# A six-stage transformer decoder on one core: expert rows fetched and results scattered block by block, and the first cross attention rewritten

### What does this kernel compute?

```python
def _L0_xattn_ref(x1, x2, x3, W1, b1, W2, b2, W3, b3):     # x2 = x, x3 = context (4, 1024, 256)
    v1 = x1 @ W1.T + b1                                     # (1024, 256)
    scores = jnp.einsum('nld,sd->nls', x2, v1) * N_BATCH ** (-0.5)
    attn = jax.nn.softmax(scores, axis=-1)
    v5 = jnp.einsum('nls,nsd->nld', attn, x3)
    v6 = v5 @ W2.T + b2
    v7 = v6 @ W3.T + b3
    return v7

def _moe(x, router_w, w1, b1, w2, b2, gamma, beta):         # layer 0: 8 experts, layer 1: 4, no inner norm
    gate_vals, gate_idx = jax.lax.top_k(x_flat @ router_w, 2)
    gate_w = jax.nn.softmax(gate_vals, axis=-1)
    h = gelu(einsum('nd,edf->enf', x_flat, w1) + b1)        # 256 -> 1024
    out = einsum('enf,efd->end', h, w2) + b2                # 1024 -> 256
    expert_out = layernorm(x_flat + out) * gamma + beta
    y = einsum('end,ne->nd', expert_out, gates)             # gates: gate_w at the two chosen experts, 0 elsewhere
```

### What does the change do?

In the first cross attention the loop over batches is unrolled and overlapped: the next batch's x is turned while this one's tiles run, and one batch's output step comes after the next batch's first tile. The scores are made from x and v1 each split into a high and a low fp32r part, in three products; the weighted sum is taken once a batch, transposed; W2 and W3 are multiplied into one matrix beforehand, and the division by the softmax sum moves behind it.

In the mixtures x is written to device memory by four plain transfers at the router's start, ahead of its weights. The router makes, for each tile of 128 slots, the list of the tokens in it and the list of the rows that its results go to, from comparisons (VectorE, GpSimd) and 32 matmuls. GpSimd then fetches each block's rows by two indirect transfers, two blocks ahead, and scatters its results by two more. After the last block eight plain transfers bring the results. The loops over blocks and batches are unrolled in the program. The zeroing of the slots is dropped.

```diff
@@ l0_cross_attention
...
+            TERMS = ((HI, LO), (LO, HI), (HI, HI))
...
+            def scores(n):
+                b, t = divmod(n, TC)
+                if t == 0:
+                    pe.wait_ge(x_low, KC * b + KC)
+                if n == 0:
+                    pe.wait_ge(v1_low, 4)
+                if n >= 2:
+                    pe.wait_ge(e_ready, n - 1)
+                for s in range(2):
+                    for j, (kc, (i, k)) in enumerate(itertools.product(range(KC), TERMS)):
+                        m = pe.matmul(bank[:, 2 * (n % 2) + s, :], XS[:, b % 2, i, kc, t * P:t * P + P],
+                                      VS[:, k, kc, s * 512:s * 512 + 512], start=(j == 0), stop=(j == 5))
+                m.then_inc(s_ready, 1)
...
+            def weighted(b):
+                pe.wait_ge(ctx_loaded[b], 16)
+                if b + 1 < B:
+                    pe.wait_ge(x_low, KC * (b + 1) + KC)
+                elif b >= 1:
+                    pe.wait_ge(ln.sum_ready, TC * b)
+                pe.wait_ge(et0_kept, TC * b + TC)
+                pe.wait_ge(et1_kept, TC * b + TC)
+                for e in range(KC):
+                    for k in range(NS):
+                        i = pe.matmul(bank[:, 6 + e, :], ctx[:, b * NS + k, e * P:e * P + P], ET[:, b % 2, k, :],
+                                      start=(k == 0), stop=(k == NS - 1))
+                    i.then_inc(o_ready, 1)
+
+            def project_out(b):
+                pe.wait_ge(oT_ready, KC * b + KC)
+                for t in range(TC):
+                    for kc in range(KC):
+                        i = pe.matmul(bank[:, 6 + t // 2, D * (t % 2):D * (t % 2) + D], oT[:, kc, t * P:t * P + P], w23[:, kc, :],
+                                      start=(kc == 0), stop=(kc == KC - 1))
+                    i.then_inc(out_ready, 1)
...
+            for n in range(NT0):
+                b, t = divmod(n, TC)
+                turn(n)
+                if t == 0 and b >= 1:
+                    project_out(b - 1)
+                if t == 1 and b + 1 < B:
+                    turn_x(b + 1)
+                if n + 2 < NT0:
+                    scores(n + 2)
+                if t == 3:
+                    weighted(b)
+            project_out(B - 1)
@@ Slots
+    def tiles(self, pool):
+
+        pool.wait_ge(self.past_ready, 1)
+        pool.wait_ge(self.numbers, 1)
+        NL = self.lists
+        past = self.past_edge[:, :, :].rearrange("p (k n) j -> p k n j", k=2)
+        for k in range(2):
+            pool.tensor_tensor(self.in_tile[:, k, :, :], past[:, k, :, 0:NL], past[:, k, :, 1:NL + 1], ALU.subtract).then_inc(self.in_tile_ready, 1)
+            pool.wait_ge(self.in_tile_ready, k + 1)
+            pool.tensor_tensor(self.token_in_tile[:, k, :, :], self.in_tile[:, k, :, :], self.token[:, :, None].to_broadcast([P, NT, NL]),
+                               ALU.mult).then_inc(self.token_ready, 1)
+
+    def gather_lists(self, g, pe):
+
+        NL = self.lists
+        for k in range(2):
+            pe.wait_ge(self.in_row_ready, k + 1)
+            pe.wait_ge(self.token_ready, k + 1)
+            for n in range(NT):
+                i = pe.matmul(g.bank[:, 3, 64 * k:64 * k + NL], self.in_row[:, k, n, :], self.token_in_tile[:, k, n, :],
+                              start=(n == 0), stop=(n == NT - 1))
+        i.then_inc(self.listed, 1)
...
-        step(dve.tensor_copy(self.routing.slot[:, :, :], self.slot_f[:, :, :]))
+        NL = self.lists
+        slot = self.slot_f[:, :, :].rearrange("p k n -> p (k n)")
+        dve.tensor_tensor(self.past_edge[:, :, :], slot[:, :, None].to_broadcast([P, 2 * NT, NL + 1]),
+                          self.edge[:, None, :].to_broadcast([P, 2 * NT, NL + 1]), ALU.is_ge).then_inc(self.past_ready, 1)
+        dve.wait_ge(self.past_ready, 1)
+        dve.tensor_reduce(self.tile[:, :], self.past_edge[:, :, 1:NL + 1], AX.X, ALU.add).then_inc(self.row_ready, 1)
+        dve.wait_ge(self.row_ready, 1)
+        dve.scalar_tensor_tensor(out=self.row[:, :], in0=self.tile[:, :], scalar=-float(P), in1=slot, op0=ALU.mult,
+                                 op1=ALU.add).then_inc(self.row_ready, 1)
+        dve.wait_ge(self.row_ready, 2)
+        for k in range(2):
+            dve.tensor_tensor(self.in_row[:, k, :, :], self.row[:, k * NT:k * NT + NT, None].to_broadcast([P, NT, P]),
+                              self.lane[:, None, :].to_broadcast([P, NT, P]), ALU.is_equal).then_inc(self.in_row_ready, 1)
+        dve.wait_ge(self.listed, 1)
+        first, second = g.bank[:, 3, 0:NL], g.bank[:, 3, 64:64 + NL]
+        step(dve.tensor_scalar(self.second[:, :], second, 0.5, float(B * L), ALU.is_ge, ALU.mult))
+        step(dve.tensor_copy(self.found[:, :], first))
+        step(dve.tensor_tensor(self.found[:, :], self.found[:, :], second, ALU.add))
+        step(dve.tensor_scalar(self.routing.source[:, :], self.found[:, :], -1.0, 0.0, ALU.add, ALU.max))
+        step(dve.tensor_scalar(self.free[:, :], self.found[:, :], 0.5, None, ALU.is_lt))
+        step(dve.tensor_tensor(self.free[:, :], self.free[:, :], self.unused, ALU.mult))
+        step(dve.tensor_tensor(self.found[:, :], self.found[:, :], self.second[:, :], ALU.add))
+        step(dve.tensor_tensor(self.found[:, :], self.found[:, :], self.free[:, :], ALU.add))
+        step(dve.tensor_scalar(self.routing.target[:, :], self.found[:, :], -1.0, None, ALU.add))
@@ both routers, ahead of the loads of the router's weights on the same queue
+def write_rows(g, sp):
+    for b in range(B):
+        sp.dma_start(g.x_rows[b * L:b * L + L, :].rearrange("(t p) d -> p t d", p=P),
+                     g.X[:, b * TC:b * TC + TC, :]).then_inc(g.x_rows_written, 16)
@@ experts
         def each_block(engine, body):
 
-            assert NB % 2 == 1
-            with engine.Fori(0, NB // 2) as pair:
-                body(pair, 0, False)
-                body(pair, 1, False)
-            body(NB // 2, 0, True)
+            for n in range(NB):
+                body(n // 2, n % 2, n == NB - 1)
...
+            for b in range(B):
+                for k in range(2):
+                    sp.dma_start(fetched[:, b * TC:b * TC + TC, k, :],
+                                 g.y_rows[k * B * L + b * L:k * B * L + b * L + L, :].rearrange("(t p) d -> p t d", p=P)).then_inc(results_fetched[b], 16)
...
-            pool.wait_ge(g.slots_zeroed, 16)
-            for n in range(NT):
-                for k in range(2):
-                    pool.indirect_dma_start(g.x_slots[0:NB * BLOCK, :], bass.IndirectOffsetOnAxis(ap=routing.slot[:, k, n:n + 1], axis=0),
-                                            X[:, n, :], None).then_inc(sent, 16)
-            pool.wait_ge(sent, 16 * 2 * NT)
+            def gather(n):
+                u = n % 2
+                if n >= 2:
+                    pool.wait_ge(turned, n - 1)
+                for t in range(BC):
+                    pool.indirect_dma_start(xs[:, u, t, :], None, g.x_rows[:, :],
+                                            bass.IndirectOffsetOnAxis(ap=routing.source[:, BC * n + t:BC * n + t + 1], axis=0)).then_inc(x_loaded[u], 16)
+
+            def scatter(n):
+                u = n % 2
+                for t in range(BC):
+                    pool.wait_ge(o_ready, BC * n + t + 1)
+                    pool.indirect_dma_start(g.y_rows[:, :], bass.IndirectOffsetOnAxis(ap=routing.target[:, BC * n + t:BC * n + t + 1], axis=0),
+                                            o[:, u, t, :], None).then_inc(stored[u], 16)
+
+            pool.wait_ge(g.x_rows_written, 16 * B * (layer + 1))
+            gather(0)
+            gather(1)
...
+                if n + 2 < NB:
+                    pool.wait_ge(xb_ready, BC * (n + 1))
+                    gather(n + 2)
...
+            for n in range(NB):
+                if normed:
+                    body(n // 2, n % 2, n == NB - 1)
+                elif n + 2 < NB:
+                    gather(n + 2)
+                scatter(n)
...
-                for t in range(TC):
-                    for k in range(2):
-                        n = b * TC + t
-                        pool.indirect_dma_start(fetched[:, n, k, :], None, g.y_slots[0:NB * BLOCK, :],
-                                                bass.IndirectOffsetOnAxis(ap=routing.slot[:, k, n:n + 1], axis=0)).then_inc(results_fetched[b], 16)
```

More of the change, by code:

```diff
@@ L719, in l0_cross_attention @@
+        VS = sb("VS", [P, 2, KC, SC], F32R)
+        XS = sb("XS", [P, 2, 2, KC, L], F32R)
+        xb = sb("xb", [P, 2, TC, D])
+        mx, nm = sb("mx", [P, 2 * TC]), sb("nm", [P, 2 * TC])
+        sums, rsum = sb("sums", [P, 2 * TC]), sb("rsum", [P, 2 * TC])
         E = sb("E", [P, 2, SC])
[L720 to L723, removed]
+        ET = sb("ET", [P, 2, NS, L])
+        oT = sb("oT", [P, KC, L])
@@ L752, in _ @@
-            with pool.Fori(0, B) as b:
+            pool.wait_ge(b23_ready, 1)
+            for b in range(B):
+                if b >= 2:
```

(160 more changed lines are left out.)

337 lines of the change are left out of this document (106 added, 231 removed).

### What does the profiler show before the change?

How to read it: one execution, slowest core, us unless ns; L and a number is a source line. 1 busy time by engine, 2 the same in 40 slices (tenths; PEclk the granted TensorE clock), 3 DMA queues, 4 the chain that set the end, 5 groups by cost and what they waited for, 6 DMA issues and landing times. The chain is left out here.

```text
span 3332.1 us, 48123 instructions
## 1 busy us (share of the span) xinstructions
PE 2748.4 (82%) x17408; PEld 1836.3 (55%) x17408; DVE 1729.5 (52%) x3026; ACT 1435.6 (43%) x2619; POOL 1161.7 (35%) x741
## 2 busy tenths in 40 slices
PE   7999998788299954888886989988988998847992
PEld 5666665455299942454554545544544554427992
DVE  3454445233266544666664676566567657522333
ACT  5867667221044412555552444334334433213440
POOL 3656555100412241111111554544445545221004
PEclk9999999899599976998987999999998999868996
DMA  4000000200377845442501000000000000024662
GB/s 149 1 1 1 1 1 1 74 0 0 117 215 234 233 123 115 79 71 58 97 5 56 10 10 20 10 7 20 10 7 17 7 8 6 7 85 158 200 221 91
DMA packets 170787, 210.57 MB, mean 63 GB/s; under 512 B 29552, under 2 KB 139120, under 8 KB 170608
## 3 DMA queue, kind: packets, MB, share of 16 engines
q1 hardware_dynamic: 162528, 191.08, 20.7%
q0 software_dynamic: 6144, 16.79, 1.5%
q10 hardware_dynamic: 1936, 0.30, 0.1%
HBM read 166.96 MB, written 38.01 MB: 62 GB/s over the span
## 5 line engine op out<-in xcount | busy, mean ns | idle before, releaser
L2435 POOL TENSOR_TENSOR c_es<-c_es,c_E 128x1024 f32<-128x1024 f32 x186 | 443.0, 2381 | 321.6 <-ACT c_E L2521 307.6
L2619 DVE TENSOR_REDUCE c_half_max<-bank 128x2 f32<-128x1024 f32 x256 | 312.1, 1219 | 184.1 <-PE bank L2805 183.1
L1470 ACT ACTIVATE e_hT<-bank,e_b1s 128x256 f32<-128x256 f32 x336 | 159.4, 474 | 361.2 <-PE bank L1496 361.2
L2521 ACT ACTIVATE c_E<-bank 128x1024 f32<-128x1024 f32 x256 | 248.7, 1022 | 132.9 <-PE bank L2831 132.9
L1506 PE MATMUL bank<-e_w2s,e_hT 128*128 128x256 f32 x1344 | 303.5, 379 | 0.0
L2844 PE MATMUL bank<-c_E,c_V 128*64 128x512 f32 x1024 | 275.9, 664 | 0.0
L1506 PEld LDWEIGHTS bank<-e_w2s,e_hT 128*128 128x128 f32 x1344 | 249.2, 190 | 30.4
L2831 PE MATMUL bank<-c_q_split,c_k_split 64*128 64x512 f32 x1536 | 220.9, 392 | 0.0
L1571 DVE TENSOR_TENSOR e_w1l<-e_w1s,e_w1h 128x2048 fp32r<-128x2048 f32 x42 | 96.3, 2292 | 238.1 <-ACT e_w1h L1462 238.1
L2805 PE MATMUL bank<-c_k_split,c_q_split 64*128 64x512 f32 x512 | 122.5, 470 | 103.7 <-DVE c_half_max L2619 92.3
L1837 POOL TENSOR_TENSOR t_A<-t_keys_r,t_wT 128x512 f32<-128x512 f32 x64 | 65.4, 1055 | 398.4 <-ACT t_wT L1913 398.4
(11 more groups left out here) (343 smaller groups left out, 5834.3 us busy)
## 6 DMA issues: line engine op xcount, KB each, us to landing
e_w1s<-in_dram SPq DMA_DIRECT2D x42, 1024.0 KB, 5.1
e_w2s<-in_dram SPq DMA_DIRECT2D x42, 1024.0 KB, 6.2
e_row<-in_dram SPq DMA_DIRECT2D x88, 128.0 KB, 5.2
e_xs<-x_slots SPq DMA_DIRECT2D x42, 256.0 KB, 3.8
y_slots<-e_o SPq DMA_DIRECT2D x42, 256.0 KB, 5.9
t_QS<-t_parts SPq DMA_DIRECT2D x64, 128.0 KB, 4.8
t_KS<-t_parts SPq DMA_DIRECT2D x64, 128.0 KB, 6.5
c_w_raw<-in_dram SPq DMA_DIRECT2D x64, 128.0 KB, 2.3
```

Source lines behind the costliest of these rows:

```text
L1470: act.activation(hT[:, f, :], h_bank(f), ACT.Gelu, bias=b1s[:, u, f:f + 1]).then_inc(hT_ready, 1)
L2435: pool.tensor_tensor(into, into, chunk, ALU.add).then_inc(es_ready, 1)
L2521: act.activation(E[:, m % ER, :, :], src, ACT.Exp).then_inc(e_ready, 1)
L2619: dve.tensor_reduce(half_max[:, u % 4, :], bank[:, 4:6, :], AX.X, ALU.max, negate=True).then_inc(half_ready, 1)
```

### How long did it take before?

| | before |
|---|---|
| time, median of 3 runs | 3334.12 us (3326.76 to 3335.62) |
| the profiled execution: time, span | 3333.78 us, 3332.1 us |
| mean granted TensorE clock of it | 0.912 |
| TensorE busy | 2748.4 us (82%) |
| VectorE, ScalarE, GpSimd busy | 1729.5, 1435.6, 1161.7 us |
| first cross attention, from its first load to the next stage's first instruction | 612.97 to 830.51 us |
| experts of layer 0, first scatter to the last norm's rstd | 859.20 to 1268.01 us |
| experts of layer 1, first scatter to the end | 2971.54 to 3332.1 us |

### What did the forecast say?

The prediction took TensorE to bound the first cross attention's batches and the expert blocks, and VectorE the part behind the last block. 3334 - 43 (cross attention) - 60 (both mixtures) = 3231 us, range 3192 to 3268.

### What happened to the run time?

Faster: a run takes 2.8% less time than it did.

| | before | changed |
|---|---|---|
| first comparison: time, median | 3330.48 us (4 runs) | 3233.92 us (4 runs, 3228.81 to 3250.46) |
| ratio, 95% interval | | 0.9718 (0.9679 to 0.9756) |
| second comparison, another occasion: median | 3331.2 us (9 runs) | 3245.92 us (5 runs, 3235.68 to 3250.22) |
| ratio, 95% interval | | 0.9741 (0.9717 to 0.9764) |
| profiled execution: time, span | 3333.78 us, 3332.1 us | 3228.81 us, 3227.1 us |

The kernel is 2.6 to 2.8% faster, by 85 us in one comparison and 97 us in the other. The first profiled execution of the changed kernel is the shortest of its nine, so the difference of the two profiled spans overstates the gain; the reading goes by stages.

A forecast was written before the change was run, and what follows sets the result against it.

The forecast's parts named there:

- The cross attention: First cross attention: overlapped batches, split scores and merged W2 and W3 give 35 to 36 us a batch, about 43 us gained.
- The start of the experts: Mixtures, before the first expert matmul: fetching two tiles' rows fits beneath the first weights, so about 38 us go.
- The router: Mixtures' routers: pay about 14 us for comparisons, matmuls and short steps, and about 7 us for weights queued behind x.
- The lists: Router: comparisons at the 2,048-element split's speed (2.29 us), two rounds of matmuls and nine short steps, about 14 us.
- The weights' place in the queue: Router: its weights now queue behind 2 MB of x, costing about 7 us.
- Layer 0 like layer 1: Mixtures: layer 0 was taken to gain as much as layer 1, 60 us in all.
- Blocks at 13.0 us: Expert blocks of the mixtures: they stay at TensorE's 13.0 us each.
- strongest way to the other side: Expert blocks: two gathers and two scatters stretch each by 3 us over 42 blocks, adding 126 us; slower had chance 0.05.
- Behind the last block: Mixtures' end: 59.6 us from first fetch to end become bound by VectorE's adding and norms, some 13 us shorter.

### Why the prediction's total was right and two of its terms were not

The main cause of the gain is the first cross attention: 217.2 us became 166.5 us, and with that function alone changed the kernel took 3281.38 us, 47.7 us less than the kernel before beside it. The two mixtures give the rest: with them alone changed it took 3295.96 us, 33.1 us less. The prediction was 3231 us; the first comparison gave 3233.92 us and a second one 3245.92 us, both inside its 3192 to 3268. That the first came within 3 us of the forecast is luck: the cross attention gave more than forecast, the mixtures less, and stages that the change does not touch happened to be short (2216 us in the profiled execution, 2233.5 in the kernel before).

- **The cross attention, forecast 43 us less.** Measured 50.7 us between its norms. The forecast said that a batch took 46.8 us because nothing of it started before the last one's output step, and it also counted scores in split products and W2 and W3 merged. All three are there, and TensorE bounds the batch, busy 33.2 us of 33.4. But that wait was the smaller part: TensorE had been busy 41.4 of the 46.8 us, so of 13.4 us a batch 8.2 came from less work on TensorE and 5.2 from the overlap. A batch was put at 35 to 36 us, and from norm to norm the last three took 33.5, 33.4 and 32.7; a tile's scores were put at 2.8 us and took 3.0.

- **The start of the experts, forecast 38 us less a layer.** Measured 36.9 us in both: from the first indirect transfer to the first expert matmul 48.8 us became 12.0 in layer 0 and 48.7 became 11.8 in layer 1. The forecast said that the fetch of two tiles' rows fits beneath the first weights, and it does: the rows were there 2.6 us before the weights' split ended, and that split now sets the start.

- **The router, forecast to pay 21 us a layer: the step that failed.** It paid 35.8 us in layer 0 and 27.1 us in layer 1. The lists were put at 14 us and added 24.1 and 23.1 us. The forecast priced the comparisons by a VectorE row and gave the two rounds of matmuls no price of their own: these 32 fp32 matmuls are 64 instructions, ran at the lower of the two clocks (1.2 GHz, a granted clock of 0.50 in that stretch), and took 13.9 us, as much as the whole term. With their operands in fp32r they took 7.0 us. The comparisons with 2,048 elements took 3.2 to 3.5 us each, not 2.3. The weights' place in the queue was put at 7 us and measured 5.9 us in layer 0 and 3.9 us in layer 1, by moving them ahead of the 2 MB of x. The remaining 5.8 us of layer 0, a term that the forecast did not have, go with the clock: up to the slots the router of the kernel before ran at a mean of 0.61, that of the changed kernel at 0.51, and with the cross attention alone changed the router of before, instruction for instruction, ran at 0.52 and took 5.8 us longer too. The kernel before was profiled once, so whether its 0.61 belongs to the kernel or to that execution stays open.

- **Layer 0 like layer 1: failed.** Layer 0's mixture gained 11.8 us, layer 1's 25.4 us, 37 us together where 60 were forecast. Layer 0 lost the clock's 5.8 us in its router and 5.8 us more in its first two blocks, where the second block's weights, once fetched beneath the scatter, came 4.25 us late for TensorE and its matmuls then ran for 3.5 us at a granted clock of 0.52.

- **Blocks at 13.0 us: right** from the third on in layer 0, 900.09 to 913.09 by GpSimd's row of the norm. The forecast's strongest way to the other side was that two gathers and two scatters stretch each block by 3 us. It did not come about: the 19 blocks of layer 1 took 0.6 us more in all.

- **Behind the last block, forecast 13 us less a layer:** measured 16.5 us from the last block's norm in layer 0 and 16.1 us from the last expert matmul in layer 1. VectorE waits 9.2 us for the first results, and then adds and normalises batch behind batch without a wait for a transfer, 7.8 us each:

```profile
3189.91 1.67 DVE L1742 SCALAR_TENSOR_TENSOR e_first<-e_fetched,m_weight,X 128x256 f32<-128x256 f32 x4 [9.21 <-DMA e_fetched<-y_rows]
```

By the stages that changed, the sum is 87.9 us less in the first profiled execution, and 84.8 in the second, where 103 were forecast: 7.7 us more than forecast in the cross attention, and 22.8 us less in the two mixtures. Of these 22.8 the routers account for 20.9 us (14.8 and 6.1), the blocks for 6.4 and the start of the experts for 2.2, and the part behind the last block gave 6.6 back. The first comparison's median, 96.6 us less, came nearer to the forecast than the stages did, because the untouched stages vary with TensorE's granted clock: they came to 2216 us in the first profiled execution of the changed kernel and to 2234.7 in the second, and its nine executions reach from 3228.81 us at a mean clock of 0.922 to 3250.46 us at 0.916. In eight profiled executions the second cross attention, the same instructions each time, took 1110.9 to 1125.3 us.

With the weights ahead of x and the lists in one pass the kernel took 3219.41 us, 26.5 us less than the changed kernel beside it, and its mixtures 27.3 us less. So these two costs of the router are shown by taking them out. They are not the same as the 22.8 us: the forecast had already counted about 7 us a layer for the weights' place in the queue.

### What carries over to other kernels?

Moving work out of a bulk transfer into the step ahead of it pays only by the difference. Price that step in instructions at the clock it will run at: in the lists TensorE ran at its lower clock of 1.2 GHz (a granted clock of 0.50), and each small fp32 matmul cost two instructions. Before calling a stage serial, read how busy its main engine is: here most of a batch's gain came from less work on TensorE. Issue what the next step waits for ahead of bulk writes on the same queue. In a long program measure a small edit by the stage that it touches; a total that varies by some 20 us hides 10.

### What did the runs show of the hardware?

- The instructions of a stage do not settle TensorE's clock in it. The same router, instruction for instruction, ran at a mean granted clock of 0.61 in the kernel before, where the first 32 matmuls with the router's weights took 0.115 us each, and of 0.52 behind the rewritten cross attention, where they took 0.214 us. TensorE had been idle 7.5 us ahead of it in the first and 6.5 us in the second. With the mixtures alone changed it had been idle 7.6 us, waited 5.2 us more for the router's weights, and ran at 0.50. What decides the rise these runs don't show.

- One fp32 matmul of 512 columns cost about 0.90 us (3.60 us for a tile's four in the kernel before) and one fp32r matmul 0.25 us (2.99 us for a tile's twelve in the changed one). The Trainium skill, FP8 and Floating Point Precision, section TensorE Precision Notes, says that true fp32 takes four passes through the array. The ratio of 3.6 here comes near that. In the lists, with 46 columns, the price followed the number of instructions instead: 64 in 13.88 us, 32 in 7.03 us.

- On one queue a small load, the router's weights, waited for the transfers ahead of it: TensorE stood still 5.5 us for it behind 2 MB of x, and not at all when it was issued first. The Trainium skill, DMA: Bandwidth & Descriptors, section Queues, rings and completion order, says that each DMA engine takes up a ring's descriptors in their order; the two traces agree.

- VectorE and GpSimd seem to take turns in the lists. GpSimd's product of 736 elements took 1.42 us beside a VectorE step of 32 elements, and 3.34 us beside a comparison of 2,048. Such a comparison took 3.4 to 3.5 us, where a subtraction of 2,048 elements took 2.29 us in the experts.

```profile
818.99 3.44 DVE L1203 TENSOR_TENSOR r_slots_in_row<-r_slots_row,r_slots_floats 128x2048 f32<-128x2048 f32 x1
...
822.35 3.50 DVE L1203 TENSOR_TENSOR r_slots_in_row<-r_slots_row,r_slots_floats 128x2048 f32<-128x2048 f32 x1
```

```profile
818.86 1.41 POOL L1127 TENSOR_TENSOR r_slots_in_tile<-r_slots_past_edge 128x736 f32<-128x736 f32 x1
820.35 3.34 POOL L1129 TENSOR_TENSOR r_slots_token_in_tile<-r_slots_in_tile,r_slots_floats 128x736 f32<-128x736 f32 x1
```

  GpSimd's subtraction ended at 820.27 us, and the comparison that began beside it ended 2.16 us later; GpSimd's product ended 1.26 us after that, and the second comparison 2.16 us after the product. Each remainder is about what the operation takes by itself, in layer 1 too (2.14 and 1.06 us). No run took one of the two engines' operations away, so this is read from the rows and not shown by an experiment.
